# One state-space layer in one block: the scan written out, the selection copies gone, A folded into the output matrix

## Chip, cores and metric

The program runs on one core of a Trainium2 chip. The metric is the device time of one execution in microseconds (us). The core's engines work side by side, each through its own list of instructions, and meet at semaphores: PE (TensorE, matmul), DVE (VectorE), ACT (ScalarE), POOL (GpSimd) and SP (SyncE, which issues the transfers here). All data are fp32.

## The reference, cut to the stage that changes

The program is a four-layer network of twelve stages over 1024 tokens (16 sequences of 64) of 256 features. The change touches one stage alone, the eleventh, `_L3_attn_ref`, a state-space layer with 512 inner channels and 16 states:

```python
xi, z = split(W_in @ x)                          # 512 channels each
u = silu(causal_conv(xi, 4 taps) + conv_b)
dt_r, Bm, Cm = split(W_x @ u)                    # 16 rows each
delta = softplus(W_dt @ dt_r + b_dt);  A = -exp(A_log)
s_t = exp(delta_t * A) * s_{t-1} + (delta_t * u_t) * B_t     # 16 states a channel
y = (sum_n s * C + Dp * u) * silu(z)
y_t = einsum('bnl,dn->bld', Cm, A) + einsum('d,bdl->bl', Dp, u)[..., None]
h = relu(concat(y, y_t) @ W_out1.T);  out = h @ W_out2.T
```

## The kernel before

`l3_attn` (L1966 to L2303) keeps channels on the 128 partitions: 512 channels are 4 blocks c, and a row holds all 1024 tokens. It first runs `normalise` (L122), which writes the transposed input `xt`, and then four blocks of its own. All engines leave a block together before the next begins.

1. The first block. SP issues nine loads (L2004). PE waits for all of them, then makes W_in·x for 8 pairs of half rows (L2016: 32 matmuls, recorded as 64); DVE convolves (L2040, L2043), ACT takes silu of both parts (L2055, L2057). After the last `u`, PE makes `x_dbl` = W_x·u (L2025), 80 rows: dt at 0, B at 32, C at 64. ACT copies it out (L2060).
2. The second block, softplus. PE makes W_dt·dt (L2071); ACT reads each result twice, as v and as |v| (L2083, L2085), then exp and ln of all of it (L2089, L2092); DVE adds max(v, 0) and multiplies by u (L2103, L2106).
3. The third block, the scan. A unit is one state n of one block c: ACT makes `state_decay` = exp(delta·A) (L2166) and zeroes the 16 sequence starts (L2170); DVE makes `state_input` = du·B ("feed", L2205), the scan (L2214) and `part` = state·C (L2220); POOL adds `part` to `y` (L2180). B and C of state n stand in psum on all partitions: PE multiplies 16 rows of `x_dbl` with a selection matrix `pick` (L2146). DVE makes `pick` and the column `a_now` by three copies for each state (`pick_state`, L2191, L2195). `state_decay`, `state_input`, `state` and `part` have two buffers each. A loop of 8 turns runs two states a turn on every engine.
4. The fourth block, the output. SP loads W_out1 and W_out2 (L2244, L2245). PE makes the whole of `y_t` (Dp·u with a repeated column, L2267, and A·C, L2268), ACT copies it out (L2295), DVE makes (y + Dp·u)·gate (L2252, L2255). PE multiplies 8 blocks with W_out1 (L2278: 64 matmuls), ACT takes relu, PE multiplies with W_out2 (L2287), DVE adds to the stream (L2258).

On DVE the order within a state, written by hand, is feed of the next unit between a scan and its `part`; at a state's last unit there is no feed there, and `pick_state` follows.

Of the kernel before, what the change touches and what calls it, by code (L numbers as in the profile page):

```python
# [1965 lines left out]
def l3_attn(env):  # L1966

    nc = env.nc
    normalise(env, env.x)
    DI = 2 * D  # L1970
    IC = DI // P
    N = 16
    TAPS = 4
    B_AT, C_AT, XD = 32, 64, 80
    sem = env.sem
    with ExitStack() as ctx:
        def sb(name, shape, dtype=F32, into=ctx):
            return env.sbuf(name, shape, dtype, into)

        u, gate, delta, du, y = (sb(n, [P, IC, T]) for n in ("u", "gate", "delta", "du", "y"))  # L1980
        neg_a, neg_a_t = sb("neg_a", [P, IC, N]), sb("neg_a_t", [XD, DI])
        d_col = sb("d_col", [P, IC])
        x_dbl = sb("x_dbl", [XD, T])
        small_loaded, a_ready = sem("small_loaded"), sem("a_ready")


        with ExitStack() as inner:
            w_in = sb("w_in", [P, DC, 2 * DI], into=inner)
            conv_w, conv_b = sb("conv_w", [P, IC, TAPS], into=inner), sb("conv_b", [P, IC], into=inner)
            w_x = sb("w_x", [P, IC, XD], into=inner)  # L1990
            conv = sb("conv", [P, 2, HALF], into=inner)
            w_dt, b_dt = sb("w_dt", [N, DI], into=inner), sb("b_dt", [P, IC], into=inner)
            loaded, filled, conv_s, conved, u_ready, gated = (
                sem(n) for n in ("loaded", "filled", "conv_chain", "conved", "u_ready", "gated"))
            dbl_filled, dbl_ready = sem("dbl_filled"), sem("dbl_ready")
            loads = [(w_in[:, :, :], "l3a_w_in"), (conv_w[:, :, :], "l3a_conv_w"), (conv_b[:, :], "l3a_conv_b"),
                     (w_x[:, :, :], "l3a_w_x"), (w_dt[:, :], "l3a_w_dt"), (b_dt[:, :], "l3a_b_dt"),
                     (d_col[:, :], "l3a_d"), (neg_a[:, :, :], "l3a_a"), (neg_a_t[C_AT:C_AT + N, :], "l3a_a_t")]
            with nc.Block() as block:

                @block.sync
                def _(sp):
                    for dst, src in loads:
                        sp.dma_start(dst, env.dram[src]).then_inc(loaded, 16)  # L2004

                @block.tensor
                def _(pe):
                    pe.wait_ge(loaded, 16 * len(loads))

                    for n in range(2 * IC):  # L2010
                        for part in range(2):
                            if n >= 4:
                                pe.wait_ge((conved, gated)[part], n - 3)
                            m, h = IC * part + n // 2, n % 2
                            for k in range(DC):
                                mm = nc.tensor.matmul(env.bank(4 * part + n % 4), w_in[:, k, m * P:(m + 1) * P],  # L2016
                                                      env.xt[:, k, h * HALF:(h + 1) * HALF],
                                                      start=(k == 0), stop=(k == DC - 1))
                            mm.then_inc(filled, 1)

                    pe.wait_ge(gated, 2 * IC)
                    pe.wait_ge(u_ready, 2 * IC)
                    for h in range(2):
                        for k in range(IC):
                            mm = nc.tensor.matmul(env.psum[0:XD, 4 + h, :], w_x[:, k, :], u[:, k, h * HALF:(h + 1) * HALF],  # L2025
                                                  start=(k == 0), stop=(k == IC - 1))
                        mm.then_inc(dbl_filled, 1)

                @block.vector
                def _(dve):  # L2030
                    chain = Chain(dve, conv_s)
                    dve.wait_ge(loaded, 16 * len(loads))
                    for n in range(2 * IC):
                        f = n // 2
                        rows = env.bank(n % 4).rearrange("p (b s) -> p b s", s=S)
                        out = conv[:, n % 2, :].rearrange("p (b s) -> p b s", s=S)
                        dve.wait_ge(filled, 2 * n + 1)
                        if n >= 2:
                            dve.wait_ge(u_ready, n - 1)
                        chain(nc.vector.tensor_scalar(out, rows, conv_w[:, f, TAPS - 1:TAPS], conv_b[:, f:f + 1],  # L2040
                                                      ALU.mult, ALU.add))
                        for back in range(1, TAPS):
                            ins = nc.vector.scalar_tensor_tensor(  # L2043
                                out[:, :, back:S], rows[:, :, 0:S - back], conv_w[:, f, TAPS - 1 - back:TAPS - back],
                                out[:, :, back:S], ALU.mult, ALU.add)
                            if back < TAPS - 1:
                                chain(ins)
                        ins.then_inc(conved, 1)

                @block.scalar  # L2050
                def _(act):
                    for n in range(2 * IC):
                        here = slice(n % 2 * HALF, (n % 2 + 1) * HALF)
                        act.wait_ge(filled, 2 * n + 2)
                        nc.scalar.activation(gate[:, n // 2, here], env.bank(4 + n % 4), ACT.Silu).then_inc(gated, 1)  # L2055
                        act.wait_ge(conved, n + 1)
                        nc.scalar.activation(u[:, n // 2, here], conv[:, n % 2, :], ACT.Silu).then_inc(u_ready, 1)  # L2057
                    for h in range(2):
                        act.wait_ge(dbl_filled, h + 1)
                        nc.scalar.copy(x_dbl[:, h * HALF:(h + 1) * HALF], env.psum[0:XD, 4 + h, :]  # L2060
                                       ).then_inc(dbl_ready, 1)


            dt_filled, v_ready, abs_ready, e_ready, ln_ready, delta_ready, y_zero = (
                sem(n) for n in ("dt_filled", "v_ready", "abs_ready", "e_ready", "ln_ready", "delta_ready", "y_zero"))
            with nc.Block() as block:

                @block.tensor
                def _(pe):
                    for n in range(2 * IC):  # L2070
                        nc.tensor.matmul(env.bank(n), w_dt[:, n // 2 * P:(n // 2 + 1) * P],  # L2071
                                         x_dbl[0:N, n % 2 * HALF:(n % 2 + 1) * HALF], start=True, stop=True
                                         ).then_inc(dt_filled, 1)
# [39 lines left out]
        with ExitStack() as inner:  # L2113
# [12 lines left out]
            with nc.Block() as block:  # L2126
# [9 lines left out]
                def _(pe):  # L2136
# [14 lines left out]
                    for e in range(2):  # L2151
                        spread_rows(0, e)
# [611 lines left out]
```

## Time and profile before

| what | value |
| --- | --- |
| median of 3 runs | 5668.47 us (5664.97 to 5669.39) |
| the profiled execution's own time | 5676.89 us |
| its span in the profile | 5674.6 us |
| busy share of the span: PE, DVE, ACT, POOL | 82%, 66%, 54%, 9% |
| mean granted TensorE clock | 0.891 of full speed |

The profile gives starts in us from the span's start. The granted clock is a share of TensorE's full 2.4 GHz; 0.50 is the lower of its two levels, 1.2 GHz. A matmul's busy time overlaps the next one's, so what PE needs is read from starts.

### The profile page before, as it was taken

What the parts mean: (1) busy time and instruction counts of PE and PEld (TensorE: products, weight loads), DVE (VectorE), ACT (ScalarE), POOL (GpSimd) and SP (SyncE); (2) the same over time, 40 slices, a digit from 0 to 9 for tenths busy, and PEclk for the clock granted to TensorE, in tenths of its full rate; (3) what the DMA queues carried; (4) which work ended last, traced back from release to release, by engine and by line L of the source; (5) the groups of instructions that cost most, each with busy time, mean ns of one, the idle gap of its engine ahead of it and who ended that gap; (6) DMA issues with size and microseconds to landing.
All of it is one profiled execution on the core that took longest, in us unless ns stands there. A gap on an engine that the chain in (4) does not pass through costs nothing. (4 is left out here: it accounts for less than half of the span.)

```text
span 5674.6 us, 139144 instructions
## 1 busy us (share of the span) xinstructions
PE 4646.5 (82%) x61486; PEld 3385.7 (60%) x61486; DVE 3725.5 (66%) x4573; ACT 3084.3 (54%) x3570; POOL 533.0 (9%) x466
## 2 busy tenths in 40 slices
PE   7998999879799999978499999419799998213697
PEld 5666666556556777758277777318577775001397
DVE  6999999956446777743757777540377776797122
ACT  6888888821115788732267777313388775322021
POOL 1000000000001000001010000010200000565101
PEclk9999999988899999975799999759899998556798
DMA  1000000000001111000111110028311110000196
GB/s 65 25 25 25 25 25 25 2 27 14 23 33 57 37 39 47 25 10 0 40 52 42 37 38 26 8 70 310 122 37 49 37 37 11 0 0 19 65 342 230
DMA packets 84218, 297.99 MB, mean 53 GB/s; under 512 B 25008, under 2 KB 52656, under 8 KB 60112
## 3 DMA queue, kind: packets, MB, share of 16 engines
q1 hardware_dynamic: 73968, 275.18, 13.7%
q8 instruction: 470, 7.70, 0.6%
q0 software_dynamic: 3072, 8.39, 0.5%
q10 hardware_dynamic: 6624, 6.03, 0.3%
q14 instruction: 84, 0.69, 0.0%
HBM read 272.27 MB, written 17.30 MB: 51 GB/s over the span
## 5 line engine op out<-in xcount | busy, mean ns | idle before, releaser
L753 DVE TENSOR_TENSOR l0xscores<-l0xscores,l0xmax_spread 128x1536 f32<-128x1536 f32 (+1 forms) x256 | 483.9, 1891 | 39.7 <-ACT l0xmax_spread L708 39.5
L698 ACT ACTIVATE l0xscores<-l0xscores 128x1536 f32<-128x1536 f32 (+1 forms) x256 | 408.0, 1594 | 171.0 <-DVE l0xscores L753 169.5
L688 ACT COPY l0xscores<-psum_all 128x1536 f32<-128x1536 f32 (+1 forms) x256 | 395.5, 1545 | 7.8 <-PE psum_all L559 7.8
L762 DVE TENSOR_TENSOR l0xmax_halves<-l0xscores 128x1024 f32<-128x1024 f32 x256 | 313.8, 1226 | 37.8 <-ACT l0xscores L688 37.8
L559 PE MATMUL psum_all<-l0xq_block,l0xk_ring 32*128 32x128 f32 x6656 | 260.3, 287 | 74.0 <-ACT l0xscores L688 48.2
L559 PEld LDWEIGHTS psum_all<-l0xq_block,l0xk_ring 32*128 32x128 f32 x6656 | 215.1, 188 | 126.3 <-issue 118.6
L2146 PE MATMUL psum_all<-x_dbl,pick 16*128 16x512 f32 x128 | 61.3, 1094 | 270.7 <-DVE pick L2195 270.7
L753 DVE TENSOR_TENSOR l1xscores<-l1xscores,l1xmax_spread 128x1536 f32<-128x1536 f32 (+1 forms) x128 | 242.7, 1898 | 42.4 <-ACT l1xmax_spread L708 42.1
L589 PE MATMUL psum_all<-l0xscores,l0xv 128*17 128x128 f32 x6656 | 237.2, 279 | 39.9 <-ACT l0xscores L698 32.1
L753 DVE TENSOR_TENSOR l3xscores<-l3xscores,l3xmax_spread 128x1536 f32<-128x1536 f32 (+1 forms) x128 | 242.7, 1898 | 41.3 <-ACT l3xmax_spread L708 41.1
L753 DVE TENSOR_TENSOR l2xscores<-l2xscores,l2xmax_spread 128x1536 f32<-128x1536 f32 (+1 forms) x128 | 242.7, 1898 | 39.2 <-ACT l2xmax_spread L708 38.9
L688 ACT COPY l2xscores<-psum_all 128x1536 f32<-128x1536 f32 (+1 forms) x128 | 198.2, 1549 | 116.1 <-PE psum_all L569 116.1
L1346 ACT ACTIVATE hidden<-psum_all,b_up 128x128 f32<-128x128 f32 x368 | 105.1, 369 | 287.2 <-PE psum_all L1288 287.2
L762 DVE TENSOR_TENSOR l2xmax_halves<-l2xscores 128x1024 f32<-128x1024 f32 x128 | 157.7, 1232 | 153.8 <-ACT l2xscores L688 153.8
L589 PEld LDWEIGHTS psum_all<-l0xscores,l0xv 128*17 128x17 f32 x6656 | 162.8, 99 | 156.7 <-ACT l0xscores L698 78.7
L2180 POOL TENSOR_TENSOR y<-y,part 128x1024 f32<-128x1024 f32 x64 | 241.7, 3787 | 109.2 <-DVE part L2220 109.2
L688 ACT COPY l3xscores<-psum_all 128x1536 f32<-128x1536 f32 (+1 forms) x128 | 198.0, 1547 | 65.3 <-PE psum_all L559 63.5
L688 ACT COPY l1xscores<-psum_all 128x1536 f32<-128x1536 f32 (+1 forms) x128 | 198.0, 1547 | 65.3 <-PE psum_all L559 63.5
L762 DVE TENSOR_TENSOR l3xmax_halves<-l3xscores 128x1024 f32<-128x1024 f32 x128 | 157.6, 1231 | 107.5 <-ACT l3xscores L688 106.9
L762 DVE TENSOR_TENSOR l1xmax_halves<-l1xscores 128x1024 f32<-128x1024 f32 x128 | 157.6, 1231 | 104.8 <-ACT l1xscores L688 104.2
L539 PE MATMUL psum_all<-l0xwv,l0xctx_t 128*128 128x256 f32 (+1 forms) x832 | 209.7, 394 | 4.9 <-DVEq L743 4.9
L539 PE MATMUL psum_all<-l1xwv,l1xctx_t 128*128 128x256 f32 (+1 forms) x832 | 210.0, 394 | 0.0
(471 smaller groups left out, 10997.4 us busy)
## 6 DMA issues: line engine op xcount, KB each, us to landing
l0xctx_t<-in_ctx_t SPq DMA_DIRECT2D x16, 1601.0 KB, 6.8
l1xctx_t<-in_ctx_t SPq DMA_DIRECT2D x16, 1601.0 KB, 6.7
l2xctx_t<-in_ctx_t SPq DMA_DIRECT2D x16, 1601.0 KB, 6.9
l3xctx_t<-in_ctx_t SPq DMA_DIRECT2D x16, 1601.0 KB, 6.8
w_a<-in_l2f_w SPq DMA_DIRECT2D x23, 1024.0 KB, 7.9
w<-in_l2f_w SPq DMA_DIRECT2D x23, 1024.0 KB, 5.9
w_a<-in_l3f_w1a SPq DMA_DIRECT2D x23, 1024.0 KB, 8.9
w_b<-in_l3f_w1b SPq DMA_DIRECT2D x23, 1024.0 KB, 9.8
```

The costliest lines, as they stand in the source:

```text
L539: mm = nc.tensor.matmul(env.psum[0:rows, V_BANK, (j % 2) * D:(j % 2 + 1) * D], ctx_t[:, s.at // 2 % 2, k, j * P:j * P + rows], w_v[:, k, : ...
L559: mm = nc.tensor.matmul(env.psum[:, pair, t * P:(t + 1) * P], k_ring[on, s % 2, tile * P:(tile + 1) * P], q_block[on, s % 2, 2 * h:2 * h + ...
L589: mm = nc.tensor.matmul(env.psum[32 * pair:32 * pair + VW, O_BANK, at * OW:(at + 1) * OW], v[0:rows, s // 2 % 2, tile, s % 2 * 8 + 2 * pai ...
L688: nc.scalar.copy(scores[:, g // CUTS % 2, tiles_in(g), :, :].rearrange("p t i n -> p i t n"), env.psum[:, 0:PAIRS, 0:tiles_of[g % CUTS] * ...
L698: nc.scalar.activation(here, here, ACT.Exp).then_inc(exp_done, 1)
L753: nc.vector.tensor_tensor(here, here, spread[:, u % 2, None, :].to_broadcast([P, tiles, PAIRS * P]), ALU.subtract).then_inc(lowered, 1)
L762: nc.vector.tensor_tensor(halves[:, :, :], here[:, 0:2, :], here[:, 2:4, :], ALU.max).then_inc(halved, 1)
L1346: nc.scalar.activation(hidden[:, i % 2, f, :], env.psum[:, up_bank(i, f, 0), columns(f)], func, bias=b_up[:, r, 0, f:f + 1]).then_inc(act_ ...
L2146: mm = nc.tensor.matmul(env.bank(4 * e + 2 * j + h), pick[at:at + N, e, :], x_dbl[at:at + N, h * HALF:(h + 1) * HALF], start=True, stop=Tr ...
L2180: nc.gpsimd.tensor_tensor(y[:, n % IC, :], y[:, n % IC, :], part[:, n % 2, :], ALU.add).then_inc(added, 1)
```

## The change

`l3_attn` becomes one block, and its 16 states × 4 blocks are written out as 64 units g = 4n + c. Loads go into `normalise`'s block, through its `early` argument. `x_dbl` gets an 81st row, Dp·u summed over the channels (a column added to W_x on the host).

```diff
-    normalise(env, env.x)
+        def first_loads(sp):
+            for loads, loaded in ((in_loads, in_loaded), (mid_loads, mid_loaded), (out_loads, out_loaded)):
+                for dst, src in loads:
+                    sp.dma_start(dst, env.dram[src]).then_inc(loaded, 16)
+        normalise(env, env.x, early=first_loads)
...
-                    pe.wait_ge(u_ready, 2 * IC)
-                    for h in range(2):
-                        for k in range(IC):
+                for k in range(IC):
                     for h in range(2):
+                        pe.wait_ge(u_ready, 2 * k + h + 1)
...
-                        nc.scalar.activation(delta[:, n // 2, here], env.bank(n), ACT.Identity,
-                                             bias=b_dt[:, n // 2:n // 2 + 1]).then_inc(v_ready, 1)
+                    nc.vector.tensor_scalar(delta[:, n // 2, half_of(n)], env.bank(DT_BANK[n]),
+                                            b_dt[:, n // 2:n // 2 + 1], 0.0, ALU.add, ALU.max).then_inc(pos_ready, 1)
...
+                for k in range(IC):
+                    mm = nc.tensor.matmul(env.psum[C_ROWS, M_BANK, :], neg_a[:, k, :], w_out1[:, IC + k, :],
+                                          start=(k == 0), stop=(k == IC - 1), tile_position=(0, C_AT))
...
-                        nc.vector.tensor_copy(a_now[:, e, :], neg_a[:, :, state_at].rearrange(
-                            "p c o -> p (c o)")).then_inc(picked, 1)
-                            nc.vector.tensor_copy(pick[rows, e, :], eye[rows, state_at].to_broadcast([N, P])
-                                                  ).then_inc(picked, 1)
+                                                  eye[at:at + N, n:n + 1].to_broadcast([N, P]),
+                                                  x_dbl[at:at + N, half_of(h)], start=True, stop=True,
...
+                    if g + 1 < UNITS:
+                        feed(g + 1)
+                    dve.wait_ge(stepped, g + 1)
+                    if g >= 2:
+                        dve.wait_ge(added, g - 1)
+                    nc.vector.tensor_tensor(part[:, k, :], state[:, k, :], c_n, ALU.mult).then_inc(parted, 1)
...
+                        nc.tensor.matmul(env.bank(4 * h + m), m_rows[C_ROWS, m * P:(m + 1) * P],
+                                         x_dbl[C_ROWS, half_of(h)], start=True, stop=False, tile_position=(C_AT, 0))
+                for k in range(IC):
+                    pe.wait_ge(gated_y, k + 1)
                     for h in range(2):
+                        for m in range(IC):
+                            mm = nc.tensor.matmul(env.bank(4 * h + m), w_out1[:, k, m * P:(m + 1) * P],
+                                                  y[:, k, half_of(h)], start=False, stop=(k == IC - 1))
```

The second half of the output product, y_t @ W_out1b.T, becomes a product of 17 rows: `m_rows` = (A | 1)ᵀ·W_out1b, 17 × 512, is made by 4 matmuls before the scan, copied out by ACT, and multiplied with the 17 rows of `x_dbl` (C and the new row) by 8 matmuls. `y` starts as Dp·u, written by ACT in the units of the first state, where it was zeroed by POOL and got Dp·u from DVE after the scan.

On DVE, the end of one state inside the loop before (`state` is written by the scan, which the order calls SCALAR_TENSOR_TENSOR; `a_now` and `pick` are the selection copies):

```order
L2220 TENSOR_TENSOR part<-state,psum_all 128x1024
L271 ISA x2
L2191 ISA
L2191 COPY a_now<-neg_a 128x4
L2195 ISA
L2195 COPY pick<-eye 16x128
...
L2199 REGISTER_ALU
L2205 TENSOR_TENSOR state_input<-du,psum_all 128x1024
L2211 REGISTER_ALU
L2214 SCALAR_TENSOR_TENSOR state<-state_decay,state_input 128x1024
```

and the first units of the change, from the last instruction of softplus on:

```order
L2201 TENSOR_TENSOR du<-delta,u 128x1024
L2211 TENSOR_TENSOR state_input<-du,psum_all 128x1024
L2221 SCALAR_TENSOR_TENSOR state<-state_decay,state_input 128x1024
L2211 TENSOR_TENSOR state_input<-du,psum_all 128x1024
L2228 TENSOR_TENSOR part<-state,psum_all 128x1024
L2221 SCALAR_TENSOR_TENSOR state<-state_decay,state_input 128x1024
```

The last four rows repeat to the scan's end, across the states too: a feed now stands between every scan and its `part`, and nothing stands between two states.

On PE, all of the stage in the change (`w_out_698` is W_out1, `w_out_699` is W_out2):

```order
L2040 MATMUL psum_all<-x_normed_T,w_in 128x512 x32
L2049 MATMUL psum_all<-u,w_x 81x512 x8
L2057 MATMUL psum_all<-x_dbl,w_dt 128x512 x8
L2064 MATMUL psum_all<-w_out_698,neg_a 17x512 x4
L2079 MATMUL psum_all<-x_dbl,eye 128x512 x64
L2088 MATMUL psum_all<-x_dbl,m_rows 128x512 x8
L2094 MATMUL psum_all<-y,w_out_698 128x512 x32
L2101 MATMUL psum_all<-w_out_699,gate 128x256 x32
```

Before, the scan's 64 matmuls were followed by 8 times (4 with `d_rep`, 1 with `neg_a_t`), then by 64 with W_out1 and the same 32 with W_out2. Four of the eight with `m_rows` now wait for the end of the 15th state, four for the end of the 16th.

On ACT, from the copy of `x_dbl` to the first unit of the change:

```order
L2116 COPY x_dbl<-psum_all 81x512 x2
L2120 ACTIVATE du<-psum_all,b_dt 128x512 x8
L2124 ACT_TABLE_LOAD
L2124 ACTIVATE du<-du 128x1024 x4
L2127 ACT_TABLE_LOAD
L2127 ACTIVATE du<-du 128x1024 x4
L2129 COPY m_rows<-psum_all 17x512
L2139 ACT_TABLE_LOAD
L2139 ACTIVATE state_decay<-delta,neg_a 128x1024
```

Before, 16 readings of psum stood where 8 do now, behind a table load and two exponentials of A; of those, one moved to the start of the stage (with a table load of its own) and one is gone.

## Rows read from the trace of the kernel before

**Rows 1.** Stretches: length, busy of PE, PEld, DVE, ACT, POOL, clock, DMA share, GB/s
```profile
4865.52:5207.16 341.64, 57.36 (x120) 20.67 (x117) 339.23 (x234) 93.04 (x132) 238.55 (x63) 0.50 0.00 0
5207.16:5321.80 114.64, 108.51 (x272) 50.80 (x272) 13.69 (x20) 9.47 (x16) 3.17 (x2) 0.97 0.06 23
```

**Rows 2.** Timeline (start, us, engine, line), the stage's start and the next stage's
```profile
4782.19 3.27 ACT L194 COPY x_normed_T<-psum_all 128x256 f32<-128x256 f32 x8 [1.47 <-PE psum_all L178]
4791.97 29.25 PE L2016 MATMUL psum_all<-x_normed_T,w_in 128*128 128x512 f32 x64 [6.92 <-DMA neg_a_t<-in_l3a_a_t]
...
5339.70 4.27 ACT L198 ACTIVATE x_normed_T<-psum_all,affine 128x128 f32<-128x128 f32 x16 [2.96 <-DMA affine<-in_l3f_ln_w]
5344.26 0.90 PE L893 MATMUL psum_all<-router_w,x_normed_T 128*128 128x8 f32 x5 [3.10 <-PEq L136]
```

**Rows 3.** Stretches, PE alone: time, busy, granted clock, DMA share, GB/s
```profile
4785.00:4788.00 3.00, 0.04 (x1) 1.00 0.38 115
...
4836.00:4842.00 6.00, 4.95 (x6) 0.50 0.00 0
4866.00:5212.00 346.00, 57.50 (x121) 0.50 0.00 1
```

**Rows 4.** Timeline from the product W_x·u to softplus
```profile
4823.47 7.06 PE L2025 MATMUL psum_all<-u,w_x 128*80 128x512 f32 x16 [2.25 <-ACT u L2057]
...
4830.57 0.58 ACT L2060 COPY x_dbl<-psum_all 80x512 f32<-80x512 f32 x1 [2.85 <-PE psum_all L2025]
4831.46 9.49 PE L2071 MATMUL psum_all<-x_dbl,w_dt 16*128 16x512 f32 x16 [0.93 <-PEq L1999]
4842.21 0.80 ACT L2085 ACTIVATE du<-psum_all,b_dt 128x512 f32<-128x512 f32 x1
4843.04 3.89 ACT L2089 ACTIVATE du<-du 128x1024 f32<-128x1024 f32 x4
4846.95 1.28 ACT L2092 ACT_TABLE_LOAD   x1
...
4857.86 1.23 DVE L2106 TENSOR_TENSOR du<-delta,u 128x1024 f32<-128x1024 f32 x1
```

**Rows 5.** Timeline of DVE and POOL, third unit of a state to the next state
```profile
4875.68 2.28 DVE L2214 TENSOR_TENSOR_SCAN state<-state_decay,state_input 128x1024 f32<-128x1024 f32 x1
4875.84 4.28 POOL L2180 TENSOR_TENSOR y<-y,part 128x1024 f32<-128x1024 f32 x1 [0.17 <-DVE part L2220]
...
4880.12 2.28 DVE L2214 TENSOR_TENSOR_SCAN state<-state_decay,state_input 128x1024 f32<-128x1024 f32 x1
4880.28 6.56 POOL L2180 TENSOR_TENSOR y<-y,part 128x1024 f32<-128x1024 f32 x2 [0.17 <-DVE part L2220]
...
4883.58 1.00 DVE L2191 COPY a_now<-neg_a 128x4 f32 x1
...
4887.20 1.22 DVE L2205 TENSOR_TENSOR state_input<-du,psum_all 128x1024 f32<-128x1024 f32 x1
...
4888.46 2.29 DVE L2214 TENSOR_TENSOR_SCAN state<-state_decay,state_input 128x1024 f32<-128x1024 f32 x1
```

**Rows 6.** Lines L2180 and L2214: ns of one (least/median/most), first and last start
```profile
L2180 POOL TENSOR_TENSOR y<-y,part x64: 2332/4269/4278, 4871.4 to 5208.0; 128x1024 f32<-128x1024 f32 x64
...
L2214 DVE TENSOR_TENSOR_SCAN state<-state_decay,state_input x64: 2279/2285/4174, 4866.8 to 5203.6; 128x1024 f32<-128x1024 f32 x64
```

**Rows 7.** Timeline of DVE, the first scan of the last state
```profile
5188.39 4.17 DVE L2214 TENSOR_TENSOR_SCAN state<-state_decay,state_input 128x1024 f32<-128x1024 f32 x1
```

**Rows 8.** Timeline of PE and DVE, the output
```profile
5251.40 3.67 PE L2278 MATMUL psum_all<-y,w_out 128*128 128x512 f32 x8 [0.77 <-ACT delta L2295]
...
5307.26 14.08 PE L2287 MATMUL psum_all<-w_out,gate 128*128 128x256 f32 x64 [0.69 <-ACT gate L2299]
5321.38 0.42 DVE L2258 TENSOR_TENSOR x_stream<-x_stream,psum_all 128x256 f32<-128x256 f32 x1 [1.30 <-PE psum_all L2287]
```

More of the change, by code:

```diff
@@ new lines, in _ @@
+                pe.wait_ge(mid_loaded, 16 * len(mid_loads))
+                pe.wait_ge(gated, 6)
+                for k in range(IC):
+                    for h in range(2):
+                        pe.wait_ge(u_ready, 2 * k + h + 1)
+                        mm = nc.tensor.matmul(env.psum[0:XD, 4 + h, :], w_x[:, k, :], u[:, k, half_of(h)],
+                                              start=(k == 0), stop=(k == IC - 1))
+                        if k == IC - 1:
+                            mm.then_inc(dbl_filled, 1)
@@ L2288, in _ @@
+                for t in range(NT):
+                    pe.wait_ge(h_ready, IC * (t // 4 + 1))
+                    for k in range(IC):
+                        mm = nc.tensor.matmul(env.psum[:, t, 0:D], h1[:, k, t * P:(t + 1) * P], w_out2[:, k, :],
                                               start=(k == 0), stop=(k == IC - 1))
@@ new lines, in _ @@
+                for h in range(2):
+                    act.wait_ge(dbl_filled, h + 1)
+                    nc.scalar.copy(x_dbl[:, half_of(h)], env.psum[0:XD, 4 + h, :]).then_inc(dbl_ready, 1)
+                act.wait_ge(mid_loaded, 16 * len(mid_loads))
+                for n in range(2 * IC):
+                    act.wait_ge(dt_filled, n + 1)
+                    nc.scalar.activation(du[:, n // 2, half_of(n)], env.bank(DT_BANK[n]), ACT.Abs,
+                                         bias=b_dt[:, n // 2:n // 2 + 1]).then_inc(abs_ready, 1)
@@ new lines, in _ @@
+                for c in range(IC):
+                    act.wait_ge(abs_ready, 2 * c + 2)
+                    nc.scalar.activation(du[:, c, :], du[:, c, :], ACT.Exp, scale=-1.0).then_inc(e_ready, 1)
+                for c in range(IC):
+                    act.wait_ge(e_ready, c + 1)
+                    nc.scalar.activation(du[:, c, :], du[:, c, :], ACT.Ln, bias=1.0).then_inc(ln_ready, 1)
+                act.wait_ge(m_filled, 1)
+                nc.scalar.copy(m_rows[C_ROWS, :], env.psum[C_ROWS, M_BANK, :]).then_inc(m_taken, 1)
@@ new lines, in _ @@
+                act.wait_ge(gated_y, IC)
+                for h in range(2):
+                    for m in range(IC):
+                        act.wait_ge(h_filled, IC * h + m + 1)
+                        nc.scalar.activation(h1[:, m, half_of(h)], env.bank(4 * h + m), ACT.Relu).then_inc(h_ready, 1)
+            @block.gpsimd
+            def _(pool):
+                nc.gpsimd.memset(zeros[:, :], 0.0).then_inc(zeroed, 1)
+                for g in range(UNITS):
+                    c = g % IC
+                    pool.wait_ge(parted, g + 1)
+                    if g < IC:
+                        pool.wait_ge(y_ready, c + 1)
+                    else:
+                        pool.wait_ge(added, g - IC + 1)
+                    nc.gpsimd.tensor_tensor(y[:, c, :], y[:, c, :], part[:, g % 2, :], ALU.add).then_inc(added, 1)
@@ L2685, in constants @@
     out["z_col"] = 1e-6 * (p[:, None] // 64 == np.arange(2))
[L2686 removed]
+    out["eye_rows"] = np.arange(81)[:, None] % 32 == np.arange(16)
     return {k: np.ascontiguousarray(v, dtype=np.float32) for k, v in out.items()}
```

420 lines of the change are left out of this document (156 added, 264 removed).

## The prediction, made before the changed kernel ran

> **What bounds the kernel now.** I read the stretches first. The eleventh stage runs from 4773.6 to 5321.8, about 548 of the span's 5674.6 us, and no other stage runs beside it, so what it gains or loses moves the end one to one. Within it one engine at a time sets the end. In the scan that is DVE: 339.23 busy of 341.64 us, while PE, ACT and POOL have 57, 93 and 239 [rows 1]. In the output it is PE: 108.51 of 114.64 us [rows 1].
>
> The timeline then shows how each part is chained. At the start PE waits for the loads: ACT ends the transposed input at 4785.46, the first product starts at 4791.97, and the wait's releaser is a load [rows 2]. In the scan DVE's operations follow each other without a gap, so start-to-start times are its prices: 4.44 us from scan to scan inside a state (4875.68 to 4880.12), and 8.34 across a state's end (4880.12 to 4888.46) [rows 5]. Two operations there have two durations each. An add of POOL takes 2.33 us at the least and 4.27 in the middle; a scan takes 2.285, once 4.17 [rows 6, 7]. They hold each other up: the add that starts 0.16 after a scan takes 4.28, the scan that came while an add was running takes 4.17. The selection copies suffer too: `a_now`, four elements a partition, takes 1.00 us beside an add [rows 5].
>
> **The change, part by part.** Gains carry a minus; each is against the profiled execution.
>
> *Loads.* Moved into `normalise`, SP issues them while DVE and PE work there, some 9 us earlier. The next stage loads early too: its first matmul starts at 5344.26, 0.29 after ACT's last output at 5343.97 [rows 2]. Here that gives a start at 4785.75 for 4791.97: −6.2. ACT's exponential of A with its table load (1.28 in [rows 4]) and DVE's negation go ahead of the convolution; DVE first needs PE's second matmul, about 1.7 us after the start, so they are covered.
>
> *Clock.* From 4785 to 4788 the granted clock was 1.00, in the wake of the transposes [rows 3]. The 32 input products took 29.25 us from a low clock [rows 2]. At 0.86 each (64 output matmuls from 5251.40 to 5306.57, [rows 8]) they take 27.6: −1.7. Bounds 0 and −1.7.
>
> *W_x·u.* In the new order six of the eight products use `u` blocks that are there when the input products end. PE's idle 2.25 us before them goes [rows 4]: −2.2.
>
> *Softplus.* From the second copy's end (4831.15) to the first exponential (4843.04) took 11.89 us, sixteen readings of psum on ACT [rows 4]. With eight, PE's W_dt products set the pace: one can start after the first copy, the other seven take 7/8 of 9.49, or 8.3; then a last reading 0.80 and a table load 1.28, together 10.4: −1.4. PE's clock decides: at 0.86 each, −3.8; at twice that, +2.3. DVE's eight new readings run beside ACT's. Exp, ln and the eight DVE operations stay as they are.
>
> *From softplus to the first feed.* The last `du` ended at 4859.09 [rows 4], the first feed started at 4865.52 [rows 1]: a block's end, the load of `eye`, the copies, the spread. Now the feed is DVE's next instruction: −6.4. PE must have spread state 0 by then. W_dt ends some 18 us before the feed (0.80, two table loads, 3.89 of exponentials, a first ln of about 1.1, 9.68 on DVE); the four 17-row products (at most 6.9 at the low clock) and the spread (4 more, at most 6.9) fit. Without that cover the wait would be about their excess over 18. State 1's spread waits for ACT's copy of `m_rows` behind the ln's, and has a whole state in hand.
>
> *Scan.* Inside a state nothing changes. At 14 ends 3.90 us go (8.34 less 4.44): 3.62 of copies, and 0.28 for a feed that stood alone. At the 15th end, which had no copies, 0.28 goes and so does the held-up scan, 4.17 less 2.285. Together 14 × 3.90 + 2.2 = 56.8, which leaves 284.8, or 64 × 4.45: −56.8. ACT's extra Dp·u, four in all, fits into 4.44 beside an exponential, and the loops' table loads had been hidden.
>
> *Output.* From the last `part` (5207.16) to the end were 114.64 us, of which 44.2 passed before the first W_out1 product at 5251.40 [rows 1, 8]. Now four 17-row products come first, then 32 with `y`, then W_out2. The 17-row ones have no row of their own. W_dt's 16-row products are the nearest: 1.19 each over the whole of [rows 4], with the clock at 0.50 while they still ran [rows 3]. Bounds are 0.86 at the full clock and 1.72 at half. Since the clock stands at 0.50 through the whole scan [rows 3], I take 1.72: 6.9. The 32 with `y` have the shape of the input products from a low clock, 29.25 [rows 2]. W_out2 to the last add takes 14.5 as before (5307.26 to 5321.80, [rows 8]). Sum 50.7 with 0.1 for the handover: −63.9. DVE's gate products (1.23 each) wait at most for POOL's last adds (0.9 of one under way, 2.33 for the other), so the first ends by 4.5 us and the last by 8.2; PE wants the first at 6.9 and the last some 22 us later, so they are covered.
>
> Sum: 6.2 + 1.7 + 2.2 + 1.4 + 6.4 + 56.8 + 63.9 = 138.6. The profiled execution took 5676.89 and would take 5538.3. It stands 8.4, or 0.15%, over the runs' median, so for the median I take 5668.5 − 138.6, **5530**.
>
> **The rule that speaks against it.** In the rows an add and a scan overlap in part: begun 0.16 after the scan, the add ends at 4880.12, just as the next scan starts [rows 5]. Scan and add one after the other would be 2.285 + 2.332 = 4.617 [rows 6], 0.17 more than the unit measured. The Trainium skill, "SBUF — State Buffer", section "Who interferes with whom", says that a DVE instruction with two SBUF inputs contends with a GpSimd instruction that reads SBUF, and that the first holds the shared ports for its whole length while the other fully blocks. By that rule, strictly taken, the trace's 4.44 would be too short by 0.17; on who blocks whom the rows 5 to 7 agree with it.
>
> **Rivals.**
>
> *Scan and add exclude each other fully, and the copies' time at each state's end was where POOL caught up* (a fourth add of 2.3 us fell there, [rows 5]). Then a unit is 4.617: 63 × 0.17 = +10.8, **5541**. Against it: three units in a row kept 4.44 with POOL waiting 0.17 for `part` each time.
>
> *POOL gets in ahead of the scan at each state's end*, as once before [rows 7]: 15 × 1.89 = +28, **5558**. For: the stall came at the one end without copies. Against: there `part` followed its scan with no feed between; now a feed always stands there.
>
> *The clock does not rise in the output.* 32 products at 1.72 for 29.25 is +25.8, and W_out2 doubles by 13.7: **5569**. Against: the input products began at a low clock and still averaged 0.91.
>
> *The early loads don't arrive in time, or the clock has fallen by then*: the first two terms go, +7.9, **5538**.
>
> *Slower: POOL can add only while DVE stands still.* Then each `part` waits for the add two units back, and a unit costs DVE's 4.44 plus an add of 2.33 plus a handover of 0.17 [rows 5, 6]: 63 × 2.50 = +157.5, **5688**, 0.34% slower than now. It decides from 2.2 us a unit (138.6/63). For: adds were 2.33 only beside a waiting DVE. Against: adds of 4.27 ended while DVE went on with feed and `part`.
>
> **How the numbers follow.** The forecast has 0.70, full exclusion 0.12, POOL ahead at state ends 0.06, the clock 0.05, the loads 0.04, slower 0.03. The forecast's own bounds are +3.7 (softplus) and +1.7 (clock) up, −2.4 (softplus) and −3.4 (17-row products at 0.86) down, with a few us between runs on either side: some 5515 to 5542. The range goes up to take in POOL at the state ends: 5515 to 5558, leaving out 0.08 and the forecast's tails. About 0.2% is what a measurement of this kernel tells from no change, 11 us. All cases but the last are faster by far more: faster 0.97; same 0.01, for the last case without its handovers; slower 0.02.
>
> **What would show it.** After the change: the first product 0.3 us after the transposed input; 64 units at 4.44 to 4.45 from first to last, adds at 4.27, no scan of 4.17; about 285 us of scan with the PE clock at 0.50; from the last `part` to the end about 51 us. Units of 4.6 speak for exclusion, scans of 4.17 for POOL ahead, units near 7 with DVE waiting on POOL for the slower case. The forecast is wrong if the stage falls by less than 125 us or more than 150.

## The result, and the profile after

| | before | after |
| --- | --- | --- |
| median of 4 runs | 5667.48 us (5664.97 to 5669.39) | 5530.13 us (5521.69 to 5535.99) |
| ratio, 95% interval | | 0.9757 (0.974 to 0.9774) |
| the profiled execution: own time, span | 5676.89, 5674.6 us | 5527.07, 5525.0 us |
| mean granted TensorE clock | 0.891 | 0.896 |

The medians differ by 137.35 us, where the prediction had 138.6 and 5530. It was right in the total, and in all of its terms but one. That the median was met to 0.1 us is luck, since runs of the changed kernel lie some 14 us apart; the stage, read part by part below, is the firmer comparison.

The stretches of the changed kernel, the scan and then the output (columns as in [rows 1]):

```profile
4836.75:5121.54 284.79, 60.24 (x120) 19.28 (x120) 284.72 (x194) 86.86 (x126) 268.54 (x63) 0.50 0.00 0
5121.54:5172.49 50.95, 50.44 (x136) 27.39 (x136) 10.89 (x13) 4.78 (x8) 4.17 (x2) 0.89 0.00 0
```

The same engines bound the same parts, DVE with 284.72 busy of 284.79 and PE with 50.44 of 50.95, but DVE has 40 instructions fewer than in [rows 1] and PE 136 where it had 272. POOL's busy time went up, from 238.55 to 268.54, with the same 64 adds: those that had fallen beside the selection copies now run beside scans, and take 4.27.

A state's end inside the scan (timeline of all engines, from the third unit of one state to the next):

```profile
4886.90 2.28 DVE L2221 TENSOR_TENSOR_SCAN state<-state_decay,state_input 128x1024 f32<-128x1024 f32 x1
4887.05 4.28 POOL L2164 TENSOR_TENSOR y<-y,part 128x1024 f32<-128x1024 f32 x1 [0.17 <-DVE part L2228]
4889.10 1.19 DVE L2211 TENSOR_TENSOR state_input<-du,psum_all 128x1024 f32<-128x1024 f32 x1
...
4890.21 1.21 DVE L2228 TENSOR_TENSOR part<-state,psum_all 128x1024 f32<-128x1024 f32 x1
...
4891.34 2.28 DVE L2221 TENSOR_TENSOR_SCAN state<-state_decay,state_input 128x1024 f32<-128x1024 f32 x1
```

4886.90 to 4891.34 is 4.44, the price inside a state; the same stretch cost 8.34 in [rows 5]. That it holds to the end is read from the line's own row, least, median and most in ns:

```profile
L2221 DVE TENSOR_TENSOR_SCAN state<-state_decay,state_input x64: 2282/2282/2292, 4838.0 to 5118.0; 128x1024 f32<-128x1024 f32 x64
```

No scan of 4.17 is left (most: 2.292, against 4.174 in [rows 6]), and 63 steps from 4838.0 to 5118.0 are 4.444 each.

The start of the stage and the way to the scan (timeline, start and duration):

```profile
4769.64 3.36 ACT L194 COPY x_normed_T<-psum_all 128x256 f32<-128x256 f32 x8 [1.47 <-PE psum_all L178]
...
4773.30 5.24 PE L2040 MATMUL psum_all<-x_normed_T,w_in 128*128 128x512 f32 x7 [0.70 <-PEq L136]
...
4802.84 7.03 PE L2049 MATMUL psum_all<-u,w_x 128*81 128x512 f32 x16
...
4809.90 0.58 ACT L2116 COPY x_dbl<-psum_all 81x512 f32<-81x512 f32 x1 [0.28 <-PE psum_all L2049]
...
4820.87 3.89 ACT L2124 ACTIVATE du<-du 128x1024 f32<-128x1024 f32 x4
...
4836.75 1.22 DVE L2211 TENSOR_TENSOR state_input<-du,psum_all 128x1024 f32<-128x1024 f32 x1
```

The load no longer stands behind PE's first product, which starts 0.30 after the transposed input is complete (4773.00); L2049 has no idle time before it; the first feed follows the last `du` at once.

The output (timeline of PE and DVE):

```profile
5121.46 7.61 DVE L2233 TENSOR_TENSOR y<-y,gate 128x1024 f32<-128x1024 f32 x4
...
5121.60 7.19 PE L2088 MATMUL psum_all<-x_dbl,m_rows 17*128 17x512 f32 x8 [9.60 <-DVE part L2228]
...
5128.72 29.50 PE L2094 MATMUL psum_all<-y,w_out 128*128 128x512 f32 x64
...
5158.06 13.98 PE L2101 MATMUL psum_all<-w_out,gate 128*128 128x256 f32 x64
...
5172.07 0.42 DVE L2236 TENSOR_TENSOR x_stream<-x_stream,psum_all 128x256 f32<-128x256 f32 x1 [1.30 <-PE psum_all L2101]
```

From start to start the four 17-row products take 7.12, the 32 with `y` 29.34, W_out2 to the last add 14.43. DVE's four gate products end at 5129.07; PE wants the first of them at 5128.7 and the later ones well after, so they cost nothing.

### The profile page after: what moved, and what is told of

It reads as the page before. It is cut to its first block and busy times, and to the rows that moved or that the text cites. A ratio compares the mean times of both kernels' runs of the same rounds, so it can differ in the third digit from the quotient of the medians.

```text
span 5525.0 us, 138472 instructions
## 1 busy us (share of the span) xinstructions
PE 4585.5 (83%) x61366; PEld 3351.5 (61%) x61366; DVE 3671.6 (66%) x4525; ACT 3070.2 (56%) x3552; POOL 560.3 (10%) x465
## 5 line engine op out<-in xcount | busy, mean ns | idle before, releaser
L2164 POOL TENSOR_TENSOR y<-y,part 128x1024 f32<-128x1024 f32 x64 | 272.7, 4262 | 79.6 <-DVE part L2228 79.6
L753 DVE TENSOR_TENSOR l1xscores<-l1xscores,l1xmax_spread 128x1536 f32<-128x1536 f32 (+1 forms) x128 | 242.7, 1898 | 42.4 <-ACT l1xmax_spread L708 42.1
L688 ACT COPY l3xscores<-psum_all 128x1536 f32<-128x1536 f32 (+1 forms) x128 | 197.9, 1546 | 65.5 <-PE psum_all L559 63.7
L688 ACT COPY l1xscores<-psum_all 128x1536 f32<-128x1536 f32 (+1 forms) x128 | 197.8, 1545 | 65.5 <-PE psum_all L559 63.7
L2079 PE MATMUL psum_all<-x_dbl,eye 16*128 16x512 f32 x128 | 58.8, 1066 | 208.2 <-DVE part L2228 203.3
```

Of the source, the lines that this page charges most:

```text
L688: nc.scalar.copy(scores[:, g // CUTS % 2, tiles_in(g), :, :].rearrange("p t i n -> p i t n"), env.psum[:, 0:PAIRS, 0:tiles_of[g % CUTS] * ...
L753: nc.vector.tensor_tensor(here, here, spread[:, u % 2, None, :].to_broadcast([P, tiles, PAIRS * P]), ALU.subtract).then_inc(lowered, 1)
L2079: mm = nc.tensor.matmul(env.bank(4 * e + 2 * j + h), eye[at:at + N, n:n + 1].to_broadcast([N, P]), x_dbl[at:at + N, half_of(h)], start=Tru ...
L2164: nc.gpsimd.tensor_tensor(y[:, c, :], y[:, c, :], part[:, g % 2, :], ALU.add).then_inc(added, 1)
```

## The experiments

The stage is read in the same seven parts for every kernel: from the transposed input's end to the first product (start), to the first W_x product (input), to the second `x_dbl` copy's end (W_x), to the first DVE operation on exp and ln's result (softplus), to the first feed (to feed), to the last `part`'s end (scan), to the last add to the stream (output). All in us, each from one profiled execution:

| kernel | start | input | W_x | softplus | to feed | scan | output | stage | time |
| --- | --- | --- | --- | --- | --- | --- | --- | --- | --- |
| before | 6.51 | 31.50 | 7.68 | 18.26 | 16.11 | 341.64 | 114.64 | 536.34 | 5676.89 |
| after | 0.30 | 29.54 | 7.64 | 16.68 | 9.59 | 284.79 | 50.95 | 399.49 | 5527.07 |
| after, again | 0.30 | 27.54 | 7.64 | 16.23 | 9.58 | 284.78 | 51.41 | 397.48 | 5526.75 |
| old order | 0.30 | 29.66 | 7.65 | 16.56 | 9.59 | 342.81 | 51.07 | 457.64 | 5590.01 |
| copies back | 0.29 | 27.54 | 7.65 | 16.23 | 9.59 | 327.20 | 50.68 | 439.18 | 5568.44 |
| no lead feed | 0.29 | 29.66 | 7.65 | 16.56 | 9.58 | 317.10 | 51.97 | 432.81 | 5563.83 |
| no adds | 0.29 | 29.53 | 7.65 | 16.69 | 9.59 | 284.78 | 50.94 | 399.47 | 5529.13 |
| copies, no adds | 0.29 | 29.64 | 7.65 | 16.58 | 9.59 | 294.39 | 51.36 | 409.50 | 5539.49 |
| unfolded | 0.29 | 29.66 | 7.65 | 16.56 | 10.12 | 284.78 | 109.59 | 458.65 | 5594.44 |
| late loads | 6.01 | 30.31 | 7.65 | 19.31 | 9.58 | 284.80 | 51.72 | 409.38 | 5536.95 |
| early exp | 0.29 | 29.86 | 7.65 | 13.51 | 9.58 | 284.78 | 51.00 | 396.67 | 5529.50 |
| warm both | 0.29 | 27.54 | 7.65 | 16.95 | 9.59 | 284.78 | 53.27 | 400.07 | 5530.40 |
| best | 0.29 | 27.54 | 7.65 | 12.23 | 9.58 | 284.78 | 46.55 | 388.62 | 5522.66 |

The time is the profiled execution's own. Between runs the changed kernel moves by 19 us (nine runs, 5517.22 to 5535.99), so what a few us mean is read from the stage.

**Both parts of the scan's change undone: `old_order`.** The copies return to DVE at each state's end, and the feed there goes behind `part`; the scan stays written out.

```diff
+                    ends = g % IC == IC - 1
-                    if g + 1 < UNITS:
+                    if g + 1 < UNITS and not ends:
                         feed(g + 1)
...
+                    if g % IC == IC - 1 and g + 1 < UNITS:
+                        e = n % 2
+                        nc.vector.tensor_copy(a_now[:, e, :], neg_a[:, :, n + 1:n + 2].rearrange("p c o -> p (c o)"))
+                        for at in (B_AT, C_AT):
+                            nc.vector.tensor_copy(pick[at:at + N, e, :],
+                                                  eye[at:at + N, n + 1:n + 2].to_broadcast([N, P]))
+                    if g + 1 < UNITS and ends:
+                        feed(g + 1)
```

> The changed kernel with both: copies put back at the 15 state ends, into tiles that nothing reads, and the feed behind them, so DVE has its order of before, but written out, without loops. Theory (the loops cost nothing; order and lock are all of the scan's gain): 8.34 us across each state's end as before, scan 284.8 + 15 x 3.90 = 343 us. Rival (writing out is itself worth something: register arithmetic, branches, table loads in the loop): scan shorter by several us than 343.

Its scan took 342.81, with 343 forecast, against 341.64 before. It has copies at all 15 ends, where the kernel before had them at 14 and the held-up scan of [rows 7] at the other. From scan to scan an end costs 8.31 here and 8.34 before, so the loop of 8 turns by itself had cost some half a us in all, and the rest of the scan's gain comes from the copies and the place of the feed. The copies are as dear as in [rows 5] (groups by line: line, engine, operation, shapes, count, then busy us and mean ns):

```profile
L2235 DVE COPY pick<-eye 16x128 f32<-16x128 f32 x30 | 38.3, 1278 | 0.4
L2233 DVE COPY a_now<-neg_a 128x4 f32<-128x4 f32 x15 | 15.0, 1000 | 0.0
```

**One of the two undone: `copies_back` (the copies alone are put back) and `no_lead_feed` (the feed alone goes back behind `part`).** Each has its half of the diff above.

> The changed kernel with the three selection copies of before put back on DVE at each of the 15 state ends, into tiles that nothing reads; the feed ahead stays. Theory (a copy waits for POOL's add): about 3.5 us a state, a_now near 1 us or less and one pick of about 2.3 us; scan 284.8 + 52 = 337 us. Rival (the copies cost their own 0.64 us as they do with POOL idle): scan 295 us.

> The changed kernel, but at each state's end (15 of them) the next feed follows the last part, as before the change, with no copies. Theory (POOL's add takes the shared ports whenever it comes before the scan): at every state's end the add is ahead of the next scan, as at the one end before that had no copies, so 15 scans of about 4.17 us instead of 2.28 and 0.28 us for each feed that stands alone: 15 x 2.17 = 33 us more, scan 317 us from the first feed to the end of the last part where the change has 284.8, time about 5563. Rival (the one scan of 4.17 was a singular event at the end of a loop): no scan above 2.3, 15 x 0.28 = 4 us more, scan 289 us, time about 5534.

The copies alone cost 42.4 us, 2.83 at each of 15 ends, under the 52 expected. Timelines of `copies_back`, DVE and then POOL, at a state's end:

```profile
4853.36 1.21 DVE L2229 TENSOR_TENSOR part<-state,psum_all 128x1024 f32<-128x1024 f32 x1
4854.49 0.16 DVE L2232 COPY a_now<-neg_a 128x4 f32<-128x4 f32 x1
4854.67 2.64 DVE L2234 COPY pick<-eye 16x128 f32<-16x128 f32 x2
4857.32 2.29 DVE L2222 TENSOR_TENSOR_SCAN state<-state_decay,state_input 128x1024 f32<-128x1024 f32 x1
...
4854.66 2.34 POOL L2165 TENSOR_TENSOR y<-y,part 128x1024 f32<-128x1024 f32 x1 [0.16 <-DVE part L2229]
```

`a_now` takes 0.16 where it took 1.00 in [rows 5]: it comes ahead of POOL's add, which starts at 4854.66. The two `pick` copies start 0.01 after the add and end, 2.64 later, 0.31 after it. With the feed ahead of the last `part`, the add of the unit before has ended by then; in the old order it had not, and that is the rest of the 3.62.

The feed alone in its old place cost 32.3 us (317.10 less 284.79), as forecast. Timeline of `no_lead_feed` at a state's end, DVE and then POOL:

```profile
4896.73 1.22 DVE L2229 TENSOR_TENSOR part<-state,psum_all 128x1024 f32<-128x1024 f32 x1
4897.86 1.21 DVE L2211 TENSOR_TENSOR state_input<-du,psum_all 128x1024 f32<-128x1024 f32 x1
4899.11 4.18 DVE L2221 TENSOR_TENSOR_SCAN state<-state_decay,state_input 128x1024 f32<-128x1024 f32 x1
...
4894.57 6.58 POOL L2164 TENSOR_TENSOR y<-y,part 128x1024 f32<-128x1024 f32 x2 [0.17 <-DVE part L2229]
```

Without copies and without a feed between scan and `part`, an add is already running when the next scan comes (two adds fill 4894.57 to 4901.15), and the scan takes 4.18. This is the rival "POOL gets in ahead": it is real, 2.15 at each of 15 ends, 1.90 of it the longer scan, and the one feed moved ahead of `part` is what keeps it away. The two parts don't add up to `old_order` (42.4 + 32.3 = 74.7 against 58.0), because the copies give POOL's add the time to end: with them the scan isn't held up any more (`old_order`'s 64 scans average 2.285).

**What POOL's adds cost DVE: `no_adds` and `copies_no_adds`.** POOL's 64 adds and the waits for them are taken out of the changed kernel, and out of `copies_back`:

```diff
-                for g in range(UNITS):
...
-                    nc.gpsimd.tensor_tensor(y[:, c, :], y[:, c, :], part[:, g % 2, :], ALU.add).then_inc(added, 1)
```

> The changed kernel without POOL's 64 additions of part to y: the output leaves out the sum over the states. Theory (DVE's own three operations set the unit, the adds fit beside them): scan to scan stays 4.44 to 4.45 us and the scan 284 to 285 us, the time changes by under 2 us apart from the gate products. Rival (scan and add exclude each other and the unit of 4.445 already holds a wait for the add): the unit gets shorter, by 0.1 us or more, 6 us or more in all.

> Both of the last: copies put back at the 15 state ends, POOL's additions left out (the output leaves out the sum over the states). Theory (the copies are dear only because of the adds): three copies cost 0.65 to 1.0 us a state, scan 295 to 300 us. Rival (copies are slow for a reason of their own, such as 16 partitions or a broadcast operand): 3.5 us a state, scan 337 us.

Without a single add the scan stays at 284.78. DVE's scan, least, median and most in ns, in `no_adds`:

```profile
L2213 DVE TENSOR_TENSOR_SCAN state<-state_decay,state_input x64: 2272/2272/2291, 4840.2 to 5120.2; 128x1024 f32<-128x1024 f32 x64
```

So in the new order POOL costs DVE nothing: the whole price of sharing is on the adds, 4.27 in place of 2.33. The copies do pay. Without adds (timeline of DVE in `copies_no_adds`) they are small:

```profile
4857.76 0.16 DVE L2222 COPY a_now<-neg_a 128x4 f32<-128x4 f32 x1
4857.94 0.45 DVE L2224 COPY pick<-eye 16x128 f32<-16x128 f32 x2
```

They cost 9.6 us in all, 0.64 a state, against 2.83 beside adds: three quarters of what they cost in `copies_back` was waiting for POOL.

**The fold alone undone: `unfolded`.** The fold is the product of 17 rows, with A multiplied into W_out1 ahead of time. Without it the one block stays, but `y_t` is made whole after the scan, copied out by ACT, and multiplied with W_out1:

```diff
+                for n in range(2 * IC):
+                    for k in range(IC):
+                        nc.tensor.matmul(env.bank(n), d_rep[:, k, :], u[:, k, half_of(n)], start=(k == 0), stop=False)
+                    nc.tensor.matmul(env.bank(n), neg_a_t[C_AT:C_AT + N, n // 2 * P:(n // 2 + 1) * P],
...
+                for k in range(2 * IC):
                     for h in range(2):
...
+                                                  (y if k < IC else y_t)[:, k % IC, half_of(h)],
```

> The changed kernel with the fold alone undone: y_t is made whole after the scan as before, copied out by ACT, and multiplied with W_out1 (64 products in place of 8 of 17 rows and 32). It stays in the one block, with early loads and one product order. Theory (the fold, not the merging of the blocks, is the output's gain): the 8 blocks of y_t cost 4.7 us each and the 32 more products 0.86 each, so from the last part's end to the last add some 110 us where the changed kernel has 50.95, 114.64 before; the stage some 459, the time about 5590. Rival (most of the gain is the merging of the blocks, loads that are there, and y's products that start early): the output clearly under 100, the time under 5578.

The output took 109.59: the fold is worth 58.6 of the 63.7 that the output gained. The other 5.1 fall to the block end, the loads and the product order, which no run takes apart. Timeline of PE, the first `d_rep` products of `y_t`, and the two halves of the product with W_out1:

```profile
5128.87 5.41 PE L2085 MATMUL psum_all<-u,d_rep 128*128 128x512 f32 x8 [30.87 <-DVE part L2235]
...
5168.87 27.70 PE L2094 MATMUL psum_all<-y,w_out 128*128 128x512 f32 x64 [0.77 <-ACT delta L2151]
5196.41 27.63 PE L2094 MATMUL psum_all<-delta,w_out 128*128 128x512 f32 x64
```

40.0 us pass from the first `d_rep` product to the first with W_out1, and its second half takes 27.5 more.

**The early loads alone undone: `late_loads`.** `first_loads` goes from `normalise` to the layer's own SP block.

> The changed kernel with its loads issued in its own block instead of in normalise's. Theory: the first product waits for the first four loads, 5 to 6.5 us after the transposed input instead of 0.3, stage 5 to 6 us longer. Rival (the loads were hidden or the clock gains it back): under 2 us.

The start went back to 6.01. A load is again what PE waits for, here that of A, where [rows 2] has that of A transposed:

```profile
4779.29 30.48 PE L2044 MATMUL psum_all<-x_normed_T,w_in 128*128 128x512 f32 x64 [6.42 <-DMA neg_a<-in_l3a_a]
```

The stage lost 9.9 us, more than either forecast: 5.7 at the start and 3.4 in input and softplus, where the clock was lower (the eight W_dt products took 11.66, against 9.04 and 8.58 in the two executions of the changed kernel). The last 0.8 lie in the output, which lies anywhere from 50.68 to 51.97 in kernels with the same output code. A wait ahead of a chain of products can cost more than its length; this is one execution.

**More from PE and ACT: `early_exp`, `warm_both`.** `early_exp` puts each exponential behind the two readings that it needs, in place of all four behind all eight:

```diff
-                for c in range(IC):
-                    act.wait_ge(abs_ready, 2 * c + 2)
-                    nc.scalar.activation(du[:, c, :], du[:, c, :], ACT.Exp, scale=-1.0).then_inc(e_ready, 1)
+                    if n % 2 == 1:
+                        c = n // 2
+                        act.wait_ge(abs_ready, 2 * c + 2)
+                        nc.scalar.activation(du[:, c, :], du[:, c, :], ACT.Exp, scale=-1.0).then_inc(e_ready, 1)
```

> The changed kernel with each of softplus's four exponentials on ACT right behind the two readings that it needs, instead of behind all eight. Theory (PE's products of W_dt set the pace there, with ACT idle between readings): the table load and three of the four exponentials are hidden, from the second copy of x_dbl to DVE's first add 12.5 us instead of 16.7; all the rest as before, stage 4.2 us shorter. Rival (ACT is the bound in softplus): no change.

Softplus took 13.51 for 16.68, 1.0 short of the forecast, and the stage 396.67 for 399.49: with the exponentials in between ACT needs 2.24 a block (two readings and one exponential; the readings of one block start at 4820.36, those of the next at 4822.60), so ACT, no longer PE, sets the pace behind its table load.

`warm_both` puts products whose result is not used ahead of two places where PE begins at a low clock: ten of 128x128 ahead of `normalise`'s transposes, and eight full ones ahead of the 17-row products.

```diff
+                    for _ in range(warm):
+                        nc.tensor.matmul(env.psum[:, 7, 256:384], env.ident[:, :], env.ident[:, :], start=True, stop=True)
...
+                pe.wait_ge(parted, (N - 1) * IC + 1)
+                for d in range(8):
+                    nc.tensor.matmul(env.bank(d % 4), w_out1[:, 0, 0:P], u[:, 0, 0:HALF], start=True, stop=True)
```

> The changed kernel with idle PE work added to raise its clock: 10 products of 128x128 by 128 columns ahead of the transposes in normalise, and 8 products of 128x128 by 512 into banks that are overwritten, from the second unit of the last state on. Theory (the clock of PE is the one term missed): input products 27.6 us from the first to the next kind instead of 29.5; at the end the last four 17-row products 3.5 instead of 7.2 and the 32 with y 27.6 instead of 29.3, output 45.5 us from the last part to the last add instead of 50.95; stage 7.3 us shorter. Rival (17-row products are slow for their rows, or the clock falls again while they run): output not under 49 us.

The first half came out as forecast, 27.54 for the input products. The second did not: the output took 53.27, where 45.5 was forecast and 50.95 measured without it. Stretches of PE in `warm_both` (time, busy, granted clock, DMA share, GB/s), and its products in the same time:

```profile
5120.00:5122.00 2.00, 2.00 (x6) 1.00 0.00 0
5122.00:5124.00 2.00, 2.00 (x4) 0.62 0.00 0
5124.00:5126.00 2.00, 2.00 (x3) 0.50 0.00 0
...
5136.00:5138.00 2.00, 2.00 (x6) 0.97 0.00 0
```

```profile
5110.21 9.82 PE L2089 MATMUL psum_all<-u,w_out 128*128 128x512 f32 x16 [18.43 <-DVE part L2233]
5119.96 11.56 PE L2093 MATMUL psum_all<-x_dbl,m_rows 17*128 17x512 f32 x16
5131.46 30.04 PE L2099 MATMUL psum_all<-y,w_out 128*128 128x512 f32 x64
```

The full products brought the clock to 1.00, but it fell to 0.50 while PE stood in its 17-row products, without a gap, and came back only in the products with `y`. So nothing was gained. The loss has another source, which the edit brought in beside the clock: the full products stand ahead of all eight 17-row products. In the changed kernel the first four ran long before the scan ended (timeline of PE in `after`):

```profile
5104.81 7.19 PE L2088 MATMUL psum_all<-x_dbl,m_rows 17*128 17x512 f32 x8 [13.99 <-DVE part L2228]
```

In `warm_both` they start at 5119.96 and only 2.55 us of the 17-row work is done when the scan ends at 5122.51. The other 8.95 stand in the output, where the changed kernel has 7.18 from the scan's end to the first product with `y`: 1.8 of the 2.3 lost.

**What worked, put together: `best`.** It takes the ten products from `warm_both` and the order from `early_exp`, with the change that the last result asks for: in the output the first four 17-row products run early again, and the second four are spread among products with `y`, behind seven full products with a weight of zero. The table load for exp is also brought ahead of W_dt.

```diff
+                pe.wait_ge(parted, (N - 1) * IC + 2)
+                for d in range(7):
+                    nc.tensor.matmul(env.bank(d % 4), env.zeros[:, 0:P], u[:, 0, 0:HALF], start=False, stop=False)
+                pe.wait_ge(parted, N * IC)
+                rows17(1, 0)
+                rows17(1, 1)
+                pe.wait_ge(gated_y, 1)
+                from_y(0, 0, 0)
+                from_y(0, 0, 1)
+                rows17(1, 2)
+                from_y(0, 0, 2)
+                from_y(0, 0, 3)
+                rows17(1, 3)
```

> The changed kernel with four edits: ten 128x128 products of the identity ahead of normalise's transposes (so that the input products start at the high clock); the table load for exp ahead of W_dt and each exponential as soon as its block of du is there; in the output the 17-row products spread among full products, behind seven products with a weight of zero (which add nothing) that run while POOL's last adds end. Theory (the clock falls under many products with few rows and rises under full ones): input products 27.6 in place of 29.54, second copy to last du 12.4 to 13.5 in place of 16.68, output 46.3 in place of 50.95, stage about 389 to 390 in place of 399.5, time about 5519.5. Rival (the clock in the output does not follow the kind of product): output 51 to 53, stage 394 to 396, time about 5525.

> The changed kernel again, beside the last: every theory expects its time within its earlier runs, 5522 to 5536, and its stage within 399.5 +- 2 (27.5 or 29.6 for the input products, by the clock at their start).

Five runs of each, beside nine of before (median 5670.33):

| | median | runs | ratio to before, 95% interval |
| --- | --- | --- | --- |
| after, again | 5526.75 us | 5517.22 to 5535.40 | 0.9745 (0.9731 to 0.9758) |
| best | 5516.71 us | 5512.95 to 5523.72 | 0.9728 (0.9715 to 0.9741) |

Two of the runs of the changed kernel lie below the 5522 that was expected. The medians are 10 us apart but the intervals overlap, so the times alone don't show that `best` is faster than the changed kernel. The stage does, part by part: 388.62 for 399.49 and 397.48, with 4.0 to 4.5 less in softplus and 4.4 to 4.9 less in the output; the input products' 2.0 are gained against the first of the two executions only. PE's clock in the output (stretches as above) and its products:

```profile
5115.00:5117.00 2.00, 2.00 (x5) 0.72 0.00 0
5117.00:5119.00 2.00, 2.00 (x6) 1.00 0.00 0
...
5123.00:5125.00 2.00, 2.00 (x5) 1.00 0.00 0
```

```profile
5113.09 7.77 PE L2103 MATMUL psum_all<-u,zeros 128*128 128x512 f32 x14 [1.70 <-DVE part L2254]
5120.99 1.98 PE L2089 MATMUL psum_all<-x_dbl,m_rows 17*128 17x512 f32 x4
5122.98 1.98 PE L2093 MATMUL psum_all<-y,w_out 128*128 128x512 f32 x4
```

The clock was at 1.00 when the scan ended and stayed there: output 46.55, with 46.3 forecast.

## Why the prediction was right, step by step

Each term against the table's rows of before and after:

| term | forecast | measured | how |
| --- | --- | --- | --- |
| loads | −6.2 | −6.21 | start 6.51, now 0.30 |
| clock of the input products | −1.7 | +0.3 | 29.25 in [rows 2], now 29.54 |
| W_x·u | −2.2 | −2.29 | the idle 2.25 gone; W_x 7.68, now 7.64 |
| softplus | −1.4 | −1.58 | 18.26, now 16.68; copy to first exponential 10.39 (10.4 forecast) |
| softplus to feed | −6.4 | −6.52 | 16.11, now 9.59 |
| scan | −56.8 | −56.85 | 341.64, now 284.79 |
| output | −63.9 | −63.69 | 114.64, now 50.95 |
| sum | −138.6 | −136.85 | stage 536.34, now 399.49 |

The sum is 1.75 us from the forecast, and the clock's term alone is 2.0 off. In softplus the prediction's own numbers, 11.89 less 10.4, give −1.5 and not −1.4; the measured −1.58 is nearer to that.

**The step that failed is the clock**, "they take 27.6: −1.7". It was read from one stretch of one execution, [rows 3], where the clock stood at 1.00 right after the transposes. Stretches of PE in the changed kernel (transposes in the first, input products from the second on):

```profile
4768.90:4773.00 4.10, 3.68 (x16) 0.50 1.00 327
4773.00:4777.00 4.00, 3.70 (x5) 0.50 0.87 365
4777.00:4778.00 1.00, 1.00 (x4) 0.83 0.08 33
```

and in the same kernel, timed again:

```profile
4771.00:4775.00 4.00, 3.51 (x16) 0.59 0.97 304
4775.00:4777.00 2.00, 1.78 (x4) 1.00 1.05 451
```

The first execution got 1.00 only some 4 us into the input products, the second before they began, and they took 29.54 and 27.54. Of nine profiled executions with early loads and no added products two had it early. With ten products ahead of the transposes both (`warm_both`, `best`) took 27.54. So the gain exists, but the bound of 0 was too narrow, by 0.3 here and by 0.6 in `early_exp` (29.86); it isn't a gain to count on. When it came early (after, again) the stage gained 138.86. What decides between the two without the added products is left open.

**The scan** was right for the reasons given: the copies' time went, and no new wait for POOL took its place. `no_adds` shows the second by itself, and with it falls *full exclusion* (units of 4.617; they are 4.444 with adds and without). On the rule of the Trainium skill ("SBUF — State Buffer", section "Who interferes with whom"): that the first to come holds the ports and the other waits is borne out in both directions, adds of 4.27 behind a scan, scans of 4.18 behind an add. Taken to the letter, over the whole length of each, it doesn't fit the recorded times: an add begun 0.16 after a scan ends 4.44 after the scan's start, where 2.28 and 2.33 are 4.61. Whether the ports themselves are shared in that 0.17, or an instruction's recorded length is more than its hold on them, the records don't tell. *POOL ahead at state ends* is the rival that came nearest; the moved feed excludes it, as `no_lead_feed` shows. *POOL adds only while DVE stands still* would have shown as waits of `part` for adds; DVE was busy for 284.72 of 284.79.

**The output** had its four prices right. The four 17-row products cost 1.78 each, near the 1.72 taken for the lower clock (7.12 in all for 6.9), and the clock rose in the products with `y` as it had in the input products. *The clock does not rise* fell; *loads late* fell, and `late_loads` priced it at 9.9, where 7.9 was argued.

The profiled executions differ by 149.8 us, 13 more than the stage: the changed kernel's stage begins 12.46 us earlier (4773.00 for 4785.46), in stages whose code is the same. It belongs to the runs, not to the change: the profiled execution of before stands 9.4 over its median and that of after 3.1 under its own.

## What to carry to other kernels

Price an operation from a row in which its neighbours are the ones it will have: the tiny copies cost 0.6 us a state alone and 2.8 to 3.6 beside POOL's adds, and moving one feed by one place was worth 32 us because it keeps a scan ahead of each add. What it is worth depends on its neighbours too: with the copies still there it saves 15.6 (`old_order` less `copies_back`), so the two parts have to be priced together. Work that a later product does anyway can be folded into it ahead of time: a chain of 40 us and half of a product became 17 rows. Count a clock gain only where products put there for it bring it about.

## What had not been expected of the hardware

In these runs TensorE's clock fell while PE was busy, in products of few rows. In `warm_both` it went from 1.00 to 0.50 within eight products of 17 rows (16 records), PE busy 2.00 of each 2.00. In all 13 profiled executions it fell within W_dt's products of 16 rows, as here in the changed kernel (stretches of PE):

```profile
4809.80:4814.00 4.20, 4.20 (x11) 1.00 0.00 0
4814.00:4816.00 2.00, 2.00 (x4) 0.72 0.00 0
4816.00:4820.00 4.00, 4.00 (x6) 0.50 0.00 0
```

At the end of the scan or in the output it rose again in products of 128 rows each time, in `best` in those with a weight of zero; and where one or two 17-row products stood between products of 128 rows there, it stayed at 1.00. That the few rows are the cause fits all of this, but no run changed the number of rows alone. A busy PE is thus no sign of a high clock.
